# Expert work in 39 sorted units of 256 slot rows, seven of them placed ahead of the last routing

## The chip, the cores and the metric

The kernel runs on one NeuronCore of a Trainium2 chip. The metric is the device time of one execution in microseconds (us), the median of 3 runs.

## The reference, cut to what matters

```python
h = tok(x)                                  # embedding + projected STFT features, (2, 2048, 256)
h = h + local_attention(layernorm(h))       # window of 5 keys
xf = layernorm(h).reshape(4096, 256)
probs = softmax(xf @ router_w + router_b)   # 8 experts
topk_p, topk_i = top_k(probs, 2)
topk_p = topk_p / topk_p.sum(-1)
# rank of each of the 8192 assignments within its expert; kept while rank < cap = 1280
buf[expert * cap + rank] = xf[token]        # (8, 1280, 256)
hid = gelu(einsum('ecd,edf->ecf', buf, w1) + b1)    # f = 512
eo = einsum('ecf,efd->ecd', hid, w2) + b2
h = h + zeros.at[token].add(eo[slot] * topk_p)      # each token gets two rows
```

## The kernel before

Eight groups of 512 tokens go through attention; after some of them a chunk of tokens (five chunks in all, the last two of one group each) is routed: ranks by TensorE, slots by VectorE, and the rows are scattered by GpSimd into a DRAM buffer of 8 x 1280 slot rows. Matrix products split each operand into two 16-bit parts and take three products. After the last chunk the experts are done in 16 halves of 640 rows, expert by expert and with all 1280 slots, filled or not; layer 1 takes 320 columns at a time, layer 2 takes 128 rows. Each half is loaded transposed by a DMA that waits for the rows of all chunks. GpSimd adds each result tile of 128 rows to the output with an indirect DMA, and waits between experts until the earlier adds have landed, since two experts can add to the same token.

Of the kernel before, what the change touches and what calls it, by code (L numbers as in the profile page):

```python
# [33 lines left out]
P = 128  # L34
# [19 lines left out]
HS = ST // 2  # L54
HALF = HS * P
CH = HALF // 2
# [4 lines left out]
XB = 3  # L61
GB = 4
HALVES = 2 * E
# [5 lines left out]
TILES_AFTER = {1: (-1, 2), 2: (-1, 3), 4: (-1, 4), 5: (0, 0), 7: (0, 1)}  # L69
# [21 lines left out]
NCONST = C_BLOCK + TPG  # L91
# [9 lines left out]
def build(nc, ids_frames, ids_win, window, emb, proj_w, proj_b, wq, wk, wv, bqk, bv, wr, br,  # L101
          w1, b1, w2, b2, consts, frames_of, masks, out):
    with ExitStack() as ctx:
# [16 lines left out]
        meta = sb("meta", [P, HALVES, HS, META], I32)  # L120
# [34 lines left out]
        hT = carve(reg_h, 0, P, [2, 2, FT, HALF], F16)  # L155
        y = carve(reg_h, 5120, P, [2, HS, H])
        gel = carve(reg_a, 0, P, [GB, CH])
        assert 7680 <= NT * OW and 6600 + NFP * B * FR <= NT * OW
# [6 lines left out]
        xT = carve(reg_z, 0, P, [XB, 4, HALF], F16)  # L165
        metaf = meta[:, :, :, :].bitcast(F32)
        assert XB * 4 * HALF // 2 <= NG * WIN
# [80 lines left out]
        b2s = carve(reg_p, 0, P, [E, H])  # L248
# [3 lines left out]
        ranks = bank[1][:, 2 * KEYS:2 * KEYS + 8 * E]  # L252
# [51 lines left out]
        first_landed = sem("first_landed")  # L304
        hout_sent = [sem(f"hout_sent{j}") for j in range(2)]
        scattered = [sem(f"scattered{j}") for j in range(2)]
# [15 lines left out]
        def tiles_after(k, j):  # L322

            back, s = TILES_AFTER.get(j, (0, None))
            tiles = [(k + back, s)] if s is not None and k + back >= 0 else []
            if (k, j) == (HALVES - 1, 2 * FT - 1):
                tiles += [(k, s) for s in range(2, HS)]
            return tiles
# [17 lines left out]
        def _(sp):  # L346
# [16 lines left out]
            sp.dma_start(br_s[:, :], br.partition_broadcast(P)).then_inc(ld_proj, 16)  # L363
# [51 lines left out]
            for g in range(NG):  # L415
                if 4 <= g + 3 < NG:
                    spread_inverse(g + 3)
                if g == 0:
                    fill(6)
                    sp.dma_start(out[NT:NT + ST, :, :].rearrange("t p c -> (t p) c").rearrange(  # L420
                        "(p t) c -> p t c", p=P), x2w[:, 0:ST, 0:H]).then_inc(filled, 16)
                send_residual(g)
            for j in range(2):
                sp.wait_ge(hout_sent[j], 8 * NG)
            sp.dma_start(b2s, b2.partition_broadcast(P)).then_inc(ld_b2, 16)

            for c in range(len(CHUNKS)):
                sp.wait_ge(sent_low[c], 16 * len(chunk_tiles(c)))
            for k in range(HALVES):
                if k == 2:  # L430
                    for c in range(len(CHUNKS)):
                        sp.wait_ge(sent_high[c], 16 * len(chunk_tiles(c)))
                wait(sp, l1_done, 8 * (k - XB + 1))
                if k == 0:
                    sp.dma_start_transpose(out=xT[:, 0, :, 0:CH], in_=slot_x[0:CH, 0:2 * H]).then_inc(first_landed, 16)
                    sp.dma_start_transpose(out=xT[:, 0, :, CH:HALF],
                                           in_=slot_x[CH:HALF, 0:2 * H]).then_inc(landed[0], 16)
                else:
                    sp.dma_start_transpose(out=xT[:, k % XB, :, :],
                                           in_=slot_x[k * HALF:(k + 1) * HALF, 0:2 * H]).then_inc(landed[k % XB], 16)  # L440
                wait(sp, meta_landed[k % XB], 16 * (k // XB))
                sp.dma_start(meta[:, k, :, :],
                             slot_rows.bitcast(I32)[k * HALF:(k + 1) * HALF, H:H + META].rearrange(
                                 "(s p) c -> p s c", p=P)).then_inc(meta_landed[k % XB], 16)
# [3 lines left out]
        def _(pool):  # L448
            nc.gpsimd.memset(ta[:, :, :], 0.0).then_inc(t_zero, 1)
# [15 lines left out]
            def send_rows(c, side, tiles=None):  # L465

                pool.wait_ge(slots_ready, c + 1)
                for n in tiles or chunk_tiles(c):
# [6 lines left out]
            for c in range(2):  # L475
                send_rows(c, 0)
                send_rows(c, 1)
            send_rows(2, 0)
            send_rows(2, 1, chunk_tiles(2)[:4])
            send_rows(3, 0)  # L480
            send_rows(4, 0)
            send_rows(2, 1, chunk_tiles(2)[4:])
# [5 lines left out]
            for k in range(HALVES):  # L488
# [9 lines left out]
            for j in range(2):  # L498
                pool.wait_ge(scattered[j], 80 * E)
# [3 lines left out]
        def _(act):  # L503
# [158 lines left out]
            rows_high(last, chunk_tiles(last)[1:])  # L662
            residual_rows(NG - 1)


            def gelu(k, j):
                e, c, f = k // 2, j // FT, j % FT
                n = 8 * k + j
                act.wait_ge(l1_done, n + 1)
                wait(act, lo_ready, n - GB + 1)  # L670
                nc.scalar.activation(gel[:, n % GB, :], bank[n % 4][:, 0:CH], ACT.Gelu,  # L671
                                     bias=b1s[:, e, f:f + 1],
                                     scale=1.0 / (X_SCALE * W_SCALE)).then_inc(gelu_done, 1)

            def weighted(k, s):

                e, n = k // 2, HS * k + s
# [8 lines left out]
            for k in range(HALVES):  # L686
                for j in range(2 * FT):
                    gelu(k, j)
                    for tile in tiles_after(k, j):
# [4 lines left out]
        def _(dve):  # L694
# [74 lines left out]
            dve.wait_ge(ld_proj, 16 * 7)  # L769
# [133 lines left out]
            def first_choice(c):  # L903
# [6 lines left out]
                                r16[:, at_].unsqueeze(2).to_broadcast([P, n, E]), ALU.mult, ALU.mult))  # L910
                dve.wait_ge(rt_chain, done)
# [58 lines left out]
            def places(c):  # L970
# [21 lines left out]
                if c + 1 < len(CHUNKS):  # L992
# [4 lines left out]
                    done = step(copy(before_b[:, :], before[:, :]))  # L997
                    dve.wait_ge(rt_chain, done)
# [9 lines left out]
            def attend(g):  # L1008
# [25 lines left out]
            def attend_last(g):  # L1034
# [3 lines left out]
                rows_low(before_it, chunk_tiles(before_it)[4:])  # L1038
                spreads(g, range(3))
# [29 lines left out]
            dve.wait_ge(ld_b2, 16)  # L1069
            ts(b2s, b2s, X_SCALE * W_SCALE, None, ALU.mult).then_inc(b2_ready, 1)  # L1070


            def pair(k, j):
                c, f = j // FT, j % FT
                n = 8 * k + j
                if j == 0:
                    wait(dve, y_done, HS * (k - 1))
                dve.wait_ge(gelu_done, n + 1)
                cols = slice(c * CH, (c + 1) * CH)
                ts(hT[:, k % 2, 0, f, cols], gel[:, n % GB, :], X_SCALE, None, ALU.mult).then_inc(hi_ready, 1)  # L1080
                dve.wait_ge(hi_ready, n + 1)
                stt(hT[:, k % 2, 1, f, cols], gel[:, n % GB, :], X_SCALE, hT[:, k % 2, 0, f, cols],  # L1082
                    ALU.mult, ALU.subtract).then_inc(lo_ready, 1)

            def biased(k, s):

                e = k // 2
                dve.wait_ge(y_scaled, HS * k + s + 1)
                stt(y[:, k % 2, s, :], b2s[:, e, :], metaf[:, k, s, 1 + e:2 + e], y[:, k % 2, s, :],  # L1089
# [3 lines left out]
            for k in range(HALVES):  # L1093
                for j in range(2 * FT):
                    pair(k, j)
                    for tile in tiles_after(k, j):
# [4 lines left out]
        def _(pe):  # L1101
# [33 lines left out]
            pe.wait_ge(ld_proj, 16 * 7)  # L1135
# [73 lines left out]
            def scores(g):  # L1209

                pe.wait_ge(g_ready, g + 1)
                wait(pe, masked, TPG * g)
                for c in ended(g - 3):
# [69 lines left out]

            def attend(g):
# [9 lines left out]
                for c in ended(g - 1):  # L1294
                    if more:
                        rank(c)
                if more:
# [140 lines left out]
```

## Times and profile before

| | us |
|---|---|
| median of 3 runs | 444.71 (439.72 to 452.91) |
| time of the profiled execution | 440.99 |
| its span | 439.2 |
| TensorE busy | 342.0 (78%) |
| VectorE busy | 270.4 (62%) |
| ScalarE busy | 216.6 (49%) |
| GpSimd busy | 228.9 (52%) |
| mean granted TensorE clock | 0.881 of full speed |

The page shows one execution. Busy time is the sum over the whole span, so the stages have to be told apart: the span in 40 equal slices of 11 us each shows TensorE at 0 in slices 17 and 18, and at 9 from slice 20 to slice 38.

```profile
PE   3069966986983983700599999999999999999980
POOL 1033773300185563576756475655756657476662
PEclk9998995599598696555599999999999999999996
```

### The profile page before, as it was taken

What the parts mean: (1) busy time and instruction counts of PE and PEld (TensorE: products, weight loads), DVE (VectorE), ACT (ScalarE), POOL (GpSimd) and SP (SyncE); (2) the same over time, 40 slices, a digit from 0 to 9 for tenths busy, and PEclk for the clock granted to TensorE, in tenths of its full rate; (3) what the DMA queues carried; (4) which work ended last, traced back from release to release, by engine and by line L of the source; (5) the groups of instructions that cost most, each with busy time, mean ns of one, the idle gap of its engine ahead of it and who ended that gap; (6) DMA issues with size and microseconds to landing.
All of it is one profiled execution on the core that took longest, in us unless ns stands there. A gap on an engine that the chain in (4) does not pass through costs nothing.

```text
span 439.2 us, 7014 instructions
## 1 busy us (share of the span) xinstructions
PE 342.0 (78%) x2469; PEld 262.3 (60%) x2469; DVE 270.4 (62%) x793; ACT 216.6 (49%) x464; POOL 228.9 (52%) x167
## 2 busy tenths in 40 slices
PE   3069966986983983700599999999999999999980
PEld 3067434764762752400378888888888888888860
DVE  5822675356884685873166666666666666666750
ACT  3226786675573664440245455545555545554540
POOL 1033773300185563576756475655756657476662
PEclk9998995599598696555599999999999999999996
DMA  7819916997143331255989677775589777574442
GB/s 190 236 30 375 361 40 240 392 424 251 38 174 126 112 137 53 78 202 180 212 129 155 76 111 114 111 119 98 68 105 113 117 106 115 76 98 53 49 56 29
DMA packets 83496, 63.11 MB, mean 144 GB/s; under 512 B 56209, under 2 KB 77074, under 8 KB 82083
## 3 DMA queue, kind: packets, MB, share of 16 engines
q1 hardware_dynamic: 68868, 43.25, 36.1%
q0 software_dynamic: 14592, 19.41, 25.9%
q8 instruction: 20, 0.33, 0.3%
q14 instruction: 16, 0.12, 0.1%
HBM read 16.09 MB, written 36.06 MB: 119 GB/s over the span
## 4 chain that ended last, share of the span: by engine, by line
PE 59%; DVE 16%; DMA 6%; ACT 5%; issue 4%; another core or an unknown queue 3%; POOL 2%; SPq 2%; DVEq 0%; ACTq 0%; POOLq 0%
PE bank L1323 24%; PE bank L1335 23%; DMA reg_a<-inv_rows 2%; DMA con<-consts 2%; PE bank L1118 2%; DVE reg_z L1005 2%; ACT reg_a L568 2%; POOL out L494 1%; PE bank L1216 1%; PE bank L1207 1%; DMA reg_z<-slot_rows 1%; PE bank L1248 1%; PE bank L1139 1%; PE bank L1260 1%
## 5 line engine op out<-in xcount | busy, mean ns | idle before, releaser
L494 POOL DMA_INDIRECT out<-reg_h,meta x80 | 128.2, 1603 | 80.6 <-DVE reg_h L1089 59.9
L1323 PE MATMUL bank<-reg_z,w1s 128*128 128x320 f16 x768 | 119.6, 304 | 18.1 <-DMA reg_z<-slot_rows 18.1
L1335 PE MATMUL bank<-w2s,reg_h 128*128 128x256 f16 x960 | 117.6, 273 | 0.8 <-DVE reg_h L1082 0.6
L470 POOL DMA_INDIRECT slot_rows<-reg_z,slots x64 | 65.7, 1027 | 72.8 <-DVE slots L990 50.0
L1335 PEld LDWEIGHTS bank<-w2s,reg_h 128*128 128x128 f16 x960 | 93.8, 98 | 16.3 <-DVE reg_h L1082 0.9
L1323 PEld LDWEIGHTS bank<-reg_z,w1s 128*128 128x128 f16 x768 | 76.2, 99 | 44.9 <-issue 18.2
L671 ACT ACTIVATE reg_a<-bank,b1s 128x320 f32<-128x320 f32 x128 | 67.4, 528 | 42.0 <-PE bank L1323 38.2
L1080 DVE TENSOR_SCALAR reg_h<-reg_a 128x320 f16<-128x320 f32 x128 | 43.7, 342 | 45.3 <-ACT reg_a L671 30.3
L682 ACT ACTIVATE reg_h<-bank,meta 128x256 f32<-128x256 f32 x80 | 38.0, 474 | 63.5 <-PE bank L1335 47.2
L1082 DVE SCALAR_TENSOR_TENSOR reg_h<-reg_a,reg_h 128x320 f16<-128x320 f32 x128 | 63.1, 493 | 4.4
L1089 DVE SCALAR_TENSOR_TENSOR reg_h<-reg_p,meta,reg_h 128x256 f32<-128x256 f32 x80 | 38.8, 485 | 31.8 <-ACT reg_h L682 29.9
L1260 PE MATMUL bank<-ta,reg_z 98*128 98x265 f32 x64 | 25.2, 482 | 4.4 <-issue 2.2
L1262 PE MATMUL bank<-tb,reg_a 98*128 98x265 f32 x64 | 23.5, 454 | 0.0
L457 POOL TENSOR_TENSOR w1s<-reg_h,w1s 128x1024 f16<-128x1024 f32 x6 | 12.8, 2129 | 20.1 <-ACT w1s L512 20.1
L1248 PE MATMUL bank<-reg_a 128*98 128x128 f32 x64 | 12.3, 354 | 11.1 <-ACT reg_a L574 11.1
L1248 PEld LDWEIGHTS bank<-reg_a 128*98 128x98 f32 x64 | 10.6, 223 | 17.4 <-ACT reg_a L574 16.2
L1260 PEld LDWEIGHTS bank<-ta,reg_z 98*128 98x128 f32 x64 | 13.5, 234 | 9.8 <-issue 4.7
L622 ACT ACTIVATE reg_h<-bank 128x265 f32<-128x265 f32 x32 | 12.2, 382 | 12.7 <-PE bank L1262 9.2
L1118 PE MATMUL bank<-reg_a,reg_h 128*33 128x77 f32 (+1 forms) x68 | 7.2, 283 | 12.7 <-DVE reg_h L741 12.7
L1262 PEld LDWEIGHTS bank<-tb,reg_a 98*128 98x128 f32 x64 | 14.8, 231 | 3.5
L457 POOL TENSOR_TENSOR w2s<-reg_h,w2s 128x1024 f16<-128x1024 f32 x6 | 12.8, 2129 | 6.8 <-ACT w2s L512 6.8
L585 ACT ACTIVATE reg_z<-reg_h,r 128x256 f16<-128x256 f32 x32 | 14.7, 496 | 2.6 <-DVE r L894 2.6
(166 smaller groups left out, 385.1 us busy)
## 6 DMA issues: line engine op xcount, KB each, us to landing
slot_rows<-reg_z SPq DMA_DIRECT2D x8, 1360.0 KB, 10.7
reg_h<-w SPq DMA_DIRECT2D x12, 512.0 KB, 8.3
out<-reg_p SPq DMA_DIRECT2D x8, 512.0 KB
reg_w<-w SPq DMA_DIRECT2D x4, 512.0 KB, 10.5
reg_a<-inv_rows SPq DMA_DIRECT2D x8, 193.5 KB
out<-reg_z SPq DMA_DIRECT2D x1, 1280.0 KB, 17.4
out<-reg_h,meta POOLq DMA_INDIRECT x80
reg_a<-masks SPq DMA_DIRECT2D x1, 1056.0 KB, 13.0
```

The lines of the kernel that those rows point to most:

```text
L470: nc.gpsimd.indirect_dma_start(out=slot_rows, out_offset=bass.IndirectOffsetOnAxis(ap=slots[:, side, n:n + 1], axis=0), in_=x2w[:, n % RIN ...
L494: nc.gpsimd.indirect_dma_start(out=out.rearrange("t p c -> (t p) c"), out_offset=bass.IndirectOffsetOnAxis(ap=meta[:, k, s, 0:1], axis=0), ...
L671: nc.scalar.activation(gel[:, n % GB, :], bank[n % 4][:, 0:CH], ACT.Gelu, bias=b1s[:, e, f:f + 1], scale=1.0 / (X_SCALE * W_SCALE)).then_i ...
L682: nc.scalar.activation(y[:, k % 2, s, :], bank[4 + n % 4][:, 0:H], ACT.Copy, scale=metaf[:, k, s, 1 + e:2 + e]).then_inc(y_scaled, 1)
L1080: ts(hT[:, k % 2, 0, f, cols], gel[:, n % GB, :], X_SCALE, None, ALU.mult).then_inc(hi_ready, 1)
L1082: stt(hT[:, k % 2, 1, f, cols], gel[:, n % GB, :], X_SCALE, hT[:, k % 2, 0, f, cols], ALU.mult, ALU.subtract).then_inc(lo_ready, 1)
L1089: stt(y[:, k % 2, s, :], b2s[:, e, :], metaf[:, k, s, 1 + e:2 + e], y[:, k % 2, s, :], ALU.mult, ALU.add).then_inc(y_ready, 1)
L1248: mm(bank[2][0:KZ, t * P:(t + 1) * P], ut[:, t, :], prT[:, t * P:(t + 1) * P], start=(t == 0), stop=False)
L1260: mm(bank[6 + t % 2][:, 0:OW], zall[:, g, WCTX + t * P:WCTX + (t + 1) * P], ta_b, start=True, stop=False)
L1262: mm(bank[6 + t % 2][:, 0:OW], yT[:, t * P:(t + 1) * P], tb_b, start=False, stop=True).then_inc(o_done, 1)
L1323: last = mm(bank[n % 4][:, 0:CH], w1s[:, wp, e, kt, f * P:(f + 1) * P], xT[:, k % XB, 2 * xp + kt, c * CH:(c + 1) * CH], start=(kt == 0 an ...
L1335: last = mm(bank[4 + n % 4][:, 0:H], hT[:, k % 2, hp, f, s * P:(s + 1) * P], w2s[:, wp, e, f, :], start=(f == 0 and hp == 0 and wp == 0), ...
```

## The change

The slots of each expert are cut into five units of 256 rows, 40 in all; 39 positions are run, and position p holds the unit that an order computed on the chip puts there. Units with more than 128 filled rows come first, then those with fewer (one tile of 128 rows), then empty ones; the first 35 positions run two tiles of layer 2, the last four run one. The order is worked out twice: once after the first two chunks, for seven units that those chunks filled, and once after the last chunk. Row, expert and the count of adds to wait for are listed in a table that each engine reads into registers; weights and biases are addressed by the expert's register. The seven early units' work stands in each engine's program before, and between, the last steps of routing. The output adds wait by a register's count, per run of an expert's units; eight units of result buffers replace two halves. Layer 1 takes 256 columns and rotates over three banks rather than four. The biases b2 are loaded during attention, the router bias by GpSimd at the start.

```diff
+UNIT = 2 * P
+UPE = CAP // UNIT
+NU = E * UPE
+POS = (2 * TOK + E * (UNIT - 1)) // UNIT
+BOTH = ((2 * TOK + E * (P - 1)) // P) // 2
+EARLY = 7
+EARLY_CHUNKS = 2
+RY = 8
...
+        def tiles_of(p):
+            return 2 if p < BOTH else 1
+
+        def tile_number(p, s):
+            return 2 * min(p, BOTH) + max(0, p - BOTH) + s
+
+        def tiles_after(p, j):
+
+            if p == POS - 1:
+                return [(p - 1, 0), (p, 0)] if j == FT - 1 else []
+            s = {1: 0, FT - 1: 1}.get(j, 2)
+            return [(p - 1, s)] if p and s < tiles_of(p - 1) else []
+
+        units = con[0:NU, C_IOTA:C_IOTA + NU]
+
+        def unit_values(engine, column, p, low, high):
+
+            turn, count = (0, EARLY) if p < EARLY else (1, min(8, POS - p))
+            values = nc.values_load_multi_w_load_instructions(
+                table[0:1, turn, column, p:p + count], engines=[engine], min_val=low, max_val=high)[1]
+            return {p + n: value for n, value in enumerate(values)}
+
+        def new_values(p):
+            return p == 0 or (p >= EARLY and (p - EARLY) % 8 == 0)
 
...
+            def load_units(first, last):
+
+                sp.wait_ge(table_ready, 1 if last <= EARLY else 2)
+                for p in range(first, last):
+                    if new_values(p):
+                        rows = unit_values(mybir.EngineType.SP, 0, p, 0, UNIT * (NU - 1))
+                    if p < XB:
+                        sp.wait_ge(o_done, TPG * (p + 1))
+                    else:
+                        sp.wait_ge(l1_done, FT * (p - XB + 1))
+                    b = p % XB
+                    sp.dma_start_transpose(out=xT[b], in_=slot_x[bass.ds(rows[p], UNIT), 0:2 * H]
+                                           ).then_inc(landed[b], 16)
+                    wait(sp, meta_landed[b], 16 * (p // XB))
+                    sp.dma_start(meta[:, p, :, :],
+                                 slot_rows.bitcast(I32)[bass.ds(rows[p], UNIT), H:H + META].rearrange(
+                                     "(s p) c -> p s c", p=P)).then_inc(meta_landed[b], 16)
 
...
-            send_rows(3, 1)
-            send_rows(4, 1)
             for j in range(2):
                 pool.wait_ge(hout_sent[j], 8 * NG)
 
-            for k in range(HALVES):
-                pool.wait_ge(meta_landed[k % XB], 16 * (k // XB + 1))
-                for j in range(2):
-                    wait(pool, scattered[j], 80 * (k // 2))
-                for s in range(HS):
-                    pool.wait_ge(y_ready, HS * k + s + 1)
+            for p in range(POS):
+                if p in (0, EARLY):
+                    pool.wait_ge(table_ready, 1 if p < EARLY else 2)
+                due_seen = pool.value_load(table[0:1, 0 if p < EARLY else 1, 2, p:p + 1], min_val=16,
+                                           max_val=16 + 32 * POS)
+                pool.wait_ge(scattered, due_seen)
+                pool.sem_inc(run_open, 1)
+                pool.wait_ge(meta_landed[p % XB], 16 * (p // XB + 1))
+                for s in range(tiles_of(p)):
+                    pool.wait_ge(y_ready, tile_number(p, s) + 1)
                     nc.gpsimd.indirect_dma_start(
                         out=out.rearrange("t p c -> (t p) c"),
-                        out_offset=bass.IndirectOffsetOnAxis(ap=meta[:, k, s, 0:1], axis=0),
-                        in_=y[:, k % 2, s, :], in_offset=None, compute_op=ALU.add).then_inc(scattered[k % 2], 16)
-            for j in range(2):
-                pool.wait_ge(scattered[j], 80 * E)
+                        out_offset=bass.IndirectOffsetOnAxis(ap=meta[:, p, s, 0:1], axis=0),
+                        in_=y[:, p % RY, s, :], in_offset=None, compute_op=ALU.add).then_inc(scattered, 16)
+            pool.wait_ge(scattered, 16 + 16 * tile_number(POS, 0))
 
...
+            def gelu(p, j):
+                n = FT * p + j
                 act.wait_ge(l1_done, n + 1)
                 wait(act, lo_ready, n - GB + 1)
-                nc.scalar.activation(gel[:, n % GB, :], bank[n % 4][:, 0:CH], ACT.Gelu,
-                                     bias=b1s[:, e, f:f + 1],
+                nc.scalar.activation(gel[:, n % GB, :], bank[(0, 2, 3)[n % 3]][:, 0:UNIT], ACT.Gelu,
+                                     bias=b1s[:, bass.ds(expert[p], 1), j:j + 1].rearrange("p e f -> p (e f)"),
                                      scale=1.0 / (X_SCALE * W_SCALE)).then_inc(gelu_done, 1)
 
-            def weighted(k, s):
-
...
+            def weighted(p, s):
+
+                n = tile_number(p, s)
                 if s == 0:
-                    act.wait_ge(meta_landed[k % XB], 16 * (k // XB + 1))
-                    wait(act, scattered[k % 2], 80 * e)
+                    act.wait_ge(meta_landed[p % XB], 16 * (p // XB + 1))
+                    if p >= RY:
+                        act.wait_ge(run_open, p - RY + UPE + 1)
                 act.wait_ge(y_done, n + 1)
-                nc.scalar.activation(y[:, k % 2, s, :], bank[4 + n % 4][:, 0:H], ACT.Copy,
-                                     scale=metaf[:, k, s, 1 + e:2 + e]).then_inc(y_scaled, 1)
+                nc.scalar.activation(y[:, p % RY, s, :], bank[4 + n % 4][:, 0:H], ACT.Copy,
+                                     scale=metaf[:, p, s, 1:META][:, bass.ds(expert[p], 1)]).then_inc(y_scaled, 1)
...
+            expert = {}
+            for p in range(POS):
+                if new_values(p):
+                    act.wait_ge(table_ready, 1 if p < EARLY else 2)
+                    expert.update(unit_values(mybir.EngineType.Activation, 1, p, 0, E - 1))
+                for j in range(FT):
+                    gelu(p, j)
+                    if (p, j) == (0, 1):
+                        rows_high(last, chunk_tiles(last)[2:])
+                    if (p, j) == (0, 3):
+                        residual_rows(NG - 1)
+                    for tile in tiles_after(p, j):
                         weighted(*tile)
 
...
+            def order_of(turn):
+
+                dve.wait_ge(rt_chain, rt_steps[0])
+                done = step(tt(under, key, con[0:NU, C_ID:C_ID + NU], ALU.mult))
+                dve.wait_ge(rt_chain, done)
+                done = step(red(mine, under, AX.X, ALU.add))
+                dve.wait_ge(rt_chain, done)
+                done = step(tt(run_key, mine, con[0:NU, C_INSIDE:C_INSIDE + 1], ALU.subtract))
+                step(tt(under, key, mine.to_broadcast([NU, NU]), ALU.is_lt))
+                dve.wait_ge(rt_chain, done)
+                done = step(tt(run_under, key, run_key.to_broadcast([NU, NU]), ALU.is_lt))
+                dve.wait_ge(rt_chain, done)
+                step(red(place, under, AX.X, ALU.add))
+                done = step(red(run_place, run_under, AX.X, ALU.add))
+                dve.wait_ge(rt_chain, done)
+                step(ts(due, run_place, 32.0, 16.0, ALU.mult, ALU.add))
+                done = step(ts(due_late, run_place, 16.0, 16.0 + 16.0 * BOTH, ALU.mult, ALU.add))
+                if turn == 0:
+                    done = step(ts(early_sign, place.to_broadcast([NU, NU]), float(EARLY), -64.0, ALU.is_lt, ALU.mult))
+                dve.wait_ge(rt_chain, done)
+                done = step(tt(due, due, due_late, ALU.min))
+                dve.wait_ge(rt_chain, done)
+                tt(turns, units, place.to_broadcast([NU, NU]), ALU.is_equal).then_inc(order_ready, 1)
...
+            def order_early():
+
+                have = totals.unsqueeze(2).to_broadcast([NU, E, UPE])
+                dve.wait_ge(totals_done, 1)
+                tt(under.rearrange("u (e j) -> u e j", j=UPE), have, of_units(C_FULL), ALU.is_ge).then_inc(totals_read, 1)
+                dve.wait_ge(totals_read, 1)
+                step(stt(key, under, -64.0, units, ALU.mult, ALU.add))
+                order_of(0)
...
+            def order_late():
+
+                have = totals.unsqueeze(2).to_broadcast([NU, E, UPE])
+                dve.wait_ge(totals_done, 2)
+                step(tt(under.rearrange("u (e j) -> u e j", j=UPE), have, of_units(C_MORE), ALU.is_lt))
+                tt(run_under.rearrange("u (e j) -> u e j", j=UPE), have, of_units(C_SOME), ALU.is_lt).then_inc(totals_read, 1)
+                dve.wait_ge(totals_read, 2)
+                done = step(tt(under, under, run_under, ALU.add))
+                dve.wait_ge(rt_chain, done)
+                done = step(stt(key, under, 64.0, units, ALU.mult, ALU.add))
+                dve.wait_ge(rt_chain, done)
+                step(tt(key, key, early_key, ALU.add))
+                order_of(1)
...
+            def copy_table(turn):
+
+                dve.wait_ge(listed_done, turn + 1)
+                if turn == 0:
+                    step(copy(early_key, flags))
+                copy(table[0:1, turn, :, :].rearrange("o c u -> o (c u)"), listed).then_inc(table_ready, 1)
...
+                if g == 5:
+                    order_early()
+                if g == 6:
+                    copy_table(0)
...
                 row_weights(c)
                 rows_low(before_it, chunk_tiles(before_it)[4:])
...
-            row_weights(last)
-            rows_low(last, chunk_tiles(last)[:1])
-            places(last)
-            rows_low(last, chunk_tiles(last)[1:])
...
+            expert = {}
+            for p in range(POS):
+                if new_values(p):
+                    dve.wait_ge(table_ready, 1 if p < EARLY else 2)
+                    expert.update(unit_values(mybir.EngineType.DVE, 1, p, 0, E - 1))
+                for j in range(FT):
+                    pair(p, j)
+                    if (p, j) == (0, 1):
+                        row_weights(last)
+                        rows_low(last, chunk_tiles(last)[:1])
+                        dve.wait_ge(totals_done, 2)
+                        places(last)
+                    if (p, j) == (0, 3):
+                        rows_low(last, chunk_tiles(last)[1:])
+                    if (p, j) == (1, 1):
+                        order_late()
+                    if (p, j) == (2, 1):
+                        copy_table(1)
+                    for tile in tiles_after(p, j):
                         biased(*tile)
 
...
+            def count_late():
+
+                tiles = chunk_tiles(len(CHUNKS) - 1)
+                pe.wait_ge(counts_ready, len(CHUNKS))
+                mm(totals, ones_b[:, 0:NU], before_b[:, :], start=True, stop=False)
+                for n in tiles:
+                    last = mm(totals, ones_b[:, 0:NU], counts[:, n, :], start=False, stop=(n == tiles[-1]))
+                last.then_inc(totals_done, 1)
+
+            def list_units(turn):
+
+                pe.wait_ge(order_ready, turn + 1)
+                pe.wait_ge(ranks_read, 3 if turn == 0 else len(CHUNKS))
+                if turn == 0:
+                    mm(flags, early_sign[:, :], con[0:NU, C_ID:C_ID + NU], start=True, stop=True)
+                for n, column in enumerate((con[0:NU, C_ROW:C_ROW + 1], con[0:NU, C_EXPERT:C_EXPERT + 1], due[:, :])):
+                    last = mm(listed[:, n * NU:(n + 1) * NU], column, turns[:, :], start=True, stop=True)
+                last.then_inc(listed_done, 1)
...
                     scores(g + 1)
+                if not more:
+                    list_units(0)
                 residual(g, range(TPG - 1))
                 for c in ended(g - 1):
                     if not more:
...
+            def layer1(p, j):
+                n = FT * p + j
+                if j == 0:
+                    pe.wait_ge(landed[p % XB], 16 * (p // XB + 1))
+                wait(pe, gelu_done, n - 2)
                 for kt in range(2):
                     for wp, xp in ((0, 0), (0, 1), (1, 0)):
-                        last = mm(bank[n % 4][:, 0:CH], w1s[:, wp, e, kt, f * P:(f + 1) * P],
-                                  xT[:, k % XB, 2 * xp + kt, c * CH:(c + 1) * CH],
+                        last = mm(bank[(0, 2, 3)[n % 3]][:, 0:UNIT],
+                                  w1s[:, wp, bass.ds(expert[p], 1), kt, j * P:(j + 1) * P].rearrange("p e c -> p (e c)"),
+                                  xT[p % XB][:, 2 * xp + kt, :],
...
+            def layer2(p, s):
+
+                n = tile_number(p, s)
+                pe.wait_ge(lo_ready, FT * (p + 1))
                 wait(pe, y_scaled, n - 3)
                 for f in range(FT):
                     for hp, wp in ((0, 0), (0, 1), (1, 0)):
-                        last = mm(bank[4 + n % 4][:, 0:H], hT[:, k % 2, hp, f, s * P:(s + 1) * P],
-                                  w2s[:, wp, e, f, :],
+                        last = mm(bank[4 + n % 4][:, 0:H], hT[:, p % 2, hp, f, s * P:(s + 1) * P],
+                                  w2s[:, wp, bass.ds(expert[p], 1), f, :].rearrange("p e c -> p (e c)"),
                                   start=(f == 0 and hp == 0 and wp == 0), stop=(f == FT - 1 and hp == 1))
                 last.then_inc(y_done, 1)
 
...
+            pe.wait_ge(hc_ready, NT)
+            expert = {}
+            for p in range(POS):
+                if new_values(p):
+                    pe.wait_ge(table_ready, 1 if p < EARLY else 2)
+                    expert.update(unit_values(mybir.EngineType.PE, 1, p, 0, E - 1))
+                for j in range(FT):
+                    layer1(p, j)
+                    if (p, j) == (0, 2):
+                        rank(len(CHUNKS) - 1)
+                        count_late()
+                    if (p, j) == (2, 1):
+                        list_units(1)
+                    for tile in tiles_after(p, j):
                         layer2(*tile)
 
```

## Rows read from the trace of the kernel before

**Rows 1.** Busy us of each engine by stretch, granted clock, DMA share, GB/s

```profile
184.00:190.00 6.00, 1.09 (x3) 0.34 (x1) 5.24 (x29) 2.38 (x6) 4.49 (x5) 0.50 0.46 163
190.00:196.00 6.00, 0.43 (x6) 0.31 (x6) 5.28 (x27) 3.55 (x9) 4.47 (x6) 0.50 0.50 175
196.00:202.00 6.00, 0.00 (x0) 0.00 (x0) 2.77 (x11) 0.00 (x0) 3.04 (x4) 0.50 0.84 290
202.00:208.00 6.00, 0.00 (x0) 0.00 (x0) 1.23 (x1) 0.00 (x0) 4.78 (x5) 0.50 0.26 95
208.00:214.00 6.00, 0.55 (x3) 0.35 (x4) 0.00 (x0) 0.00 (x0) 4.71 (x5) 0.50 0.91 189
```

**Rows 2.** Chain that ended last, expert stage: start us, us, what

```profile
418.06 1.31 PE bank L1335 x12
419.37 1.64 PE bank L1323 x12
```

**Rows 3.** GpSimd's output adds, 300 to 430 us, by line

```profile
L494 POOL DMA_INDIRECT out<-reg_h,meta x51 | 82.1, 1610 | 49.3 <-DVE reg_h L1089 36.0 <-issue 7.1 <-DMA out<-reg_h,meta 6.1
```

More of the change, by code:

```diff
@@ L60 @@
 KEX = 2 * WCTX
-XB = 3
+XB = 8
 GB = 4
-HALVES = 2 * E
 RING = 16
@@ L90 @@
 C_BLOCK = C_PAD + ST
-NCONST = C_BLOCK + TPG
+C_FULL = C_BLOCK + TPG
+C_MORE = C_FULL + NU
+C_SOME = C_MORE + NU
+C_ROW = C_SOME + NU
+C_EXPERT = C_ROW + 1
+C_INSIDE = C_EXPERT + 1
+NCONST = C_INSIDE + 1
 def wait(eng, sem, value):
@@ L119, in build @@
         base_b = sb("base_b", [P, E], BF16)
-        meta = sb("meta", [P, HALVES, HS, META], I32)
+        meta = sb("meta", [P, POS, 2, META], I32)
+        key, early_key, under, run_under, turns, early_sign = (sb(n, [NU, NU])[:, :] for n in (
+            "key", "early_key", "under", "run_under", "turns", "early_sign"))
+        mine, run_key, place, run_place, due, due_late = (sb(n, [NU, 1])[:, :] for n in (
+            "mine", "run_key", "place", "run_place", "due", "due_late"))
+        table = sb("table", [1, 2, 3, NU], I32)
         tri_b = sb("tri_b", [P, P], BF16)
@@ L154, in build @@
         hc = reg_h[:, :].rearrange("p (t c) -> p t c", c=OW)
[L155 to L158, printed above, removed]
+        hT = carve(reg_h, 0, P, [2, 2, FT, UNIT], F16)
+        y = carve(reg_h, 2 * FT * UNIT, P, [RY, 2, H])
+        gel = carve(reg_a, 0, P, [GB, UNIT])
+        assert 2 * FT * UNIT + RY * 2 * H <= 24 * OW
         zall = carve(reg_z, 0, KZ, [NG, WIN])
@@ L164, in build @@
         x2 = carve(reg_z, NG * WIN, P, [RING, 2 * ROW], F16)
-        xT = carve(reg_z, 0, P, [XB, 4, HALF], F16)
+        xT = [carve(reg_z, 2 * UNIT * b, P, [4, UNIT], F16) for b in range(XB)]
         metaf = meta[:, :, :, :].bitcast(F32)
-        assert XB * 4 * HALF // 2 <= NG * WIN
+        assert 2 * UNIT <= WIN and XB == NG
         stage = [carve(reg_w, 2 * FF * n, P, [2 * FF]) if n < 2 else
@@ L247, in build @@
         hout = carve(reg_p, 0, P, [2, TPG, H])
-        b2s = carve(reg_p, 0, P, [E, H])
+        b2s = carve(reg_w, 0, P, [E, H])
         bank = [ctx.enter_context(nc.psum_tensor(f"bank{i}", [P, 512], F32)) for i in range(8)]
         bank_s = [bank[0], bank[1]]
-        ranks = bank[1][:, 2 * KEYS:2 * KEYS + 8 * E]
+        at_ = 2 * KEYS + 8 * E
+        ranks = bank[1][:, 2 * KEYS:at_]
+        totals = bank[1][0:NU, at_:at_ + E]
+        flags = bank[1][0:NU, at_ + E:at_ + E + NU]
+        listed = bank[1][0:1, at_ + E + NU:at_ + E + 4 * NU]
+        assert at_ + E + 4 * NU <= 512
         slot_rows = nc.dram_tensor("slot_rows", [E * CAP + 2 * TOK, ROW], F32, kind="Internal").ap()
@@ L303, in build @@
         meta_landed = [sem(f"meta_landed{j}") for j in range(XB)]
-        first_landed = sem("first_landed")
+        scattered, run_open = sem("scattered"), sem("run_open")
+        before_ready, totals_done, totals_read, order_ready, listed_done, table_ready = (sem(n) for n in (
+            "before_ready", "totals_done", "totals_read", "order_ready", "listed_done", "table_ready"))
         hout_sent = [sem(f"hout_sent{j}") for j in range(2)]
-        scattered = [sem(f"scattered{j}") for j in range(2)]
         iota_f = con[:, C_IOTA:C_IOTA + P]
@@ L320, in chunk_of @@
             return next(c for c in range(len(CHUNKS)) if n in chunk_tiles(c))
[L322 to L328, printed above, removed]
+        def tiles_of(p):
[15 more added lines that the diff above has]
+            return p == 0 or (p >= EARLY and (p - EARLY) % 8 == 0)
         w1_v = w1.rearrange("e (k p) f -> p e k f", p=P)
@@ L421, in _ @@
                         "(p t) c -> p t c", p=P), x2w[:, 0:ST, 0:H]).then_inc(filled, 16)
+                if g == 1:
+                    sp.wait_ge(stage_free, 2 * E)
+                    sp.dma_start(b2s, b2.partition_broadcast(P)).then_inc(ld_b2, 16)
+                if g == NG - 2:
+                    for c in range(EARLY_CHUNKS):
+                        sp.wait_ge(sent_low[c], 16 * len(chunk_tiles(c)))
+                        sp.wait_ge(sent_high[c], 16 * len(chunk_tiles(c)))
+                    load_units(0, EARLY)
                 send_residual(g)
-            for j in range(2):
-                sp.wait_ge(hout_sent[j], 8 * NG)
-            sp.dma_start(b2s, b2.partition_broadcast(P)).then_inc(ld_b2, 16)
-            for c in range(len(CHUNKS)):
+            for c in range(EARLY_CHUNKS, len(CHUNKS)):
                 sp.wait_ge(sent_low[c], 16 * len(chunk_tiles(c)))
-            for k in range(HALVES):
[L430 to L444, printed above, removed]
+                sp.wait_ge(sent_high[c], 16 * len(chunk_tiles(c)))
+            load_units(EARLY, POS)
         @block.gpsimd
         def _(pool):
+            nc.gpsimd.dma_start(br_s[:, :], br.partition_broadcast(P)).then_inc(scattered, 16)
             nc.gpsimd.memset(ta[:, :, :], 0.0).then_inc(t_zero, 1)
@@ L463, in _, with send_rows @@
             pool.wait_ge(filled, 16 * (E + 1))
-            def send_rows(c, side, tiles=None):
+            def send_rows(c, side):
                 pool.wait_ge(slots_ready, c + 1)
-                for n in tiles or chunk_tiles(c):
+                for n in chunk_tiles(c):
                     pool.wait_ge(x_lo, n + 1)
@@ L661, in _ @@
             route_exps(last)
[L662 to L668, printed above, removed]
+            rows_high(last, chunk_tiles(last)[1:2])
+            def gelu(p, j):
+                n = FT * p + j
                 act.wait_ge(l1_done, n + 1)
                 wait(act, lo_ready, n - GB + 1)
-                nc.scalar.activation(gel[:, n % GB, :], bank[n % 4][:, 0:CH], ACT.Gelu,
-                                     bias=b1s[:, e, f:f + 1],
+                nc.scalar.activation(gel[:, n % GB, :], bank[(0, 2, 3)[n % 3]][:, 0:UNIT], ACT.Gelu,
+                                     bias=b1s[:, bass.ds(expert[p], 1), j:j + 1].rearrange("p e f -> p (e f)"),
@@ L1038, in attend_last @@
                 rows_low(before_it, chunk_tiles(before_it)[4:])
+                dve.wait_ge(ld_b2, 16)
+                ts(b2s, b2s, X_SCALE * W_SCALE, None, ALU.mult).then_inc(b2_ready, 1)
                 spreads(g, range(3))
@@ L1062, in _, with pair @@
             second_choice(last)
-            row_weights(last)
-            rows_low(last, chunk_tiles(last)[:1])
-            places(last)
-            rows_low(last, chunk_tiles(last)[1:])
[L1069 to L1075, printed above, removed]
+            def pair(p, j):
+                n = FT * p + j
                 if j == 0:
-                    wait(dve, y_done, HS * (k - 1))
+                    wait(dve, y_done, tile_number(p - 1, 0) if p > 1 else 0)
@@ L1083, in pair, with biased @@
                     ALU.mult, ALU.subtract).then_inc(lo_ready, 1)
[L1085 to L1089, printed above, removed]
+            def biased(p, s):
+                dve.wait_ge(y_scaled, tile_number(p, s) + 1)
+                stt(y[:, p % RY, s, :], b2s[:, bass.ds(expert[p], 1), :].rearrange("p e c -> p (e c)"),
+                    metaf[:, p, s, 1:META][:, bass.ds(expert[p], 1)], y[:, p % RY, s, :],
@@ L1090, in biased @@
                     ALU.mult, ALU.add).then_inc(y_ready, 1)
             dve.wait_ge(b2_ready, 1)
[L1093 to L1096, printed above, removed]
+            expert = {}
[17 more added lines that the diff above has]
+                    for tile in tiles_after(p, j):
@@ L1212, in scores @@
                 wait(pe, masked, TPG * g)
+                if g == NG - 1:
+                    pe.wait_ge(totals_read, 1)
                 for c in ended(g - 3):
@@ L1282, in rank, with count_early, attend @@
                    base_b[0:1, :].unsqueeze(1).to_broadcast([1, n, E]), start=False, stop=True).then_inc(ranks_done, 1)
+            def count_early():
+                pe.wait_ge(before_ready, EARLY_CHUNKS)
+                pe.wait_ge(masked, TPG * (NG - 1))
+                mm(totals, ones_b[:, 0:NU], before_b[:, :], start=True, stop=True).then_inc(totals_done, 1)
+            def count_late():
[13 more added lines that the diff above has]
+                last.then_inc(listed_done, 1)
+            def attend(g):
+                more, more2 = g + 1 < NG, g + 2 < NG
+                mix(g)
             def attend(g):
@@ L1296, in attend @@
                         rank(c)
+                if g == 5:
+                    count_early()
                 if more:
@@ L1340, in _ @@
             pe.wait_ge(stage_free, 2 * E)
-            for k in range(HALVES):
-                for j in range(2 * FT):
-                    layer1(k, j)
-                    for tile in tiles_after(k, j):
+            pe.wait_ge(hc_ready, NT)
[12 more added lines that the diff above has]
+                    for tile in tiles_after(p, j):
                         layer2(*tile)
@@ L1375, in constants @@
         con[KEX * t:KEX * (t + 1), C_BLOCK + t] = 1.0
+    unit = np.arange(NU)
+    con[:, C_FULL:C_FULL + NU] = UNIT * (unit % UPE + 1)
+    con[:, C_MORE:C_MORE + NU] = UNIT * (unit % UPE) + P + 1
+    con[:, C_SOME:C_SOME + NU] = UNIT * (unit % UPE) + 1
+    con[0:NU, C_ROW] = UNIT * unit
+    con[0:NU, C_EXPERT] = unit // UPE
+    con[0:NU, C_INSIDE] = unit % UPE
     con[:, C_PAD:C_PAD + ST] = TOK + np.arange(ST) + ST * np.arange(P)[:, None]
```

48 lines of the change are left out of this document (11 added, 37 removed).

## The prediction

> Where the change acts, two things bound the kernel. From 184 to 214 us TensorE does 2.1 us of work: it waits while VectorE ranks the last chunk, GpSimd scatters its rows and the first load lands [rows 1]. From there TensorE is back to back to the end, at 1.64 us for twelve matmuls of 320 columns in layer 1 and 1.31 us for twelve of 256 columns in layer 2 [rows 2].
>
> The change removes three things from that path. Seven early units are about 37 us of matmuls, which can begin when attention ends, near 187 us: about 25 us of the gap. The expert matmuls fall from 768 of layer 1 and 960 of layer 2 (105 + 105 us) to 936 + 888, all of 256 columns: 1824 x 0.109 = 199 us, 10 us less. The tail behind TensorE's last matmul, 14 us in which GpSimd works off its queue, should shrink to about 8 us with units of one tile at the end, 6 us less. Together 41 us.
>
> Against that: VectorE still has about 14 us of routing in the gap and now two sorts, beside the early units' own work, so TensorE will starve early, say 8 us. Each engine loads registers five times, say 1.5 us each, 7 us. GpSimd gets tight: 74 adds of 1.6 us with 0.3 us between them are 140 us, and some 16 runs of an expert instead of 8 each wait about 3 us for earlier adds to land, plus 39 register reads: near 200 us, as long as TensorE's work; that costs perhaps 6 us [rows 3]. Sum: 41 - 21 = 20 us.
>
> The strongest way to the other side: no row here prices an operand addressed by a register; if each of the 1824 matmuls lost 30 ns in TensorE's sequencer to form the address, the 55 us would make it about 480 us.
>
> I predict 424 us, with 405 to 442 us as the range. The chances are 0.79 for faster by over 2%, 0.11 for within 2%, and 0.10 for slower by over 2%.

## The result and the profile after

The changed kernel takes 450.15 us (median of 10 runs, 447.6 to 453.64) against 448.23 us of the kernel before (median of 10, 439.72 to 452.91). The ratio is 1.0183, interval 1.0101 to 1.0265: slower, by one to two and a half per cent, where 20 us less was forecast. Executions of the kernel before fall into a fast and a slow state, and the ratio counts the fast ones alone, so it is larger than the two medians say. Timed again on another chip, the changed kernel took 450.67 us and the ratio was 1.0212 (1.0162 to 1.0263). The profiled execution took 451.3 us, its span 449.5 us.

From the page of the changed kernel: two rows of the 40 slices (11.2 us each), and the groups of the two expert layers.

```profile
PE   3069966897983977630679979997999799979990
PEclk9998995699795685555589999999999999989996
...
L1467 PE MATMUL bank<-reg_z,w1s 128*128 128x256 f16 x936 | 120.6, 282 | 14.6 <-issue 14.6
L1480 PE MATMUL bank<-w2s,reg_h 128*128 x888 | 112.9, 277 | 6.3 <-DVE reg_h L1182 3.7
```

The number of matmuls is the forecast one, 936 + 888. But TensorE's row still has a 0, in slice 18 (the first slice is number 0), and from slice 23 on it falls to 7 in every fourth slice, where the kernel before had 9 throughout. The stretches that answer to those before [rows 1], of the changed kernel (busy us by engine, granted clock, DMA share, GB/s):

```profile
184.00:190.00 6.00, 4.33 (x14) 2.82 (x14) 5.59 (x25) 3.19 (x9) 2.21 (x3) 0.50 0.72 149
190.00:196.00 6.00, 1.77 (x9) 1.19 (x9) 5.32 (x28) 2.38 (x6) 4.74 (x5) 0.50 1.02 206
196.00:202.00 6.00, 2.37 (x12) 1.36 (x9) 3.52 (x15) 1.16 (x3) 4.52 (x5) 0.50 1.11 294
202.00:208.00 6.00, 0.00 (x0) 0.00 (x0) 0.73 (x4) 2.48 (x4) 4.48 (x6) 0.50 0.37 127
208.00:214.00 6.00, 0.05 (x1) 0.05 (x2) 0.57 (x3) 1.14 (x3) 4.43 (x5) 0.50 0.30 107
214.00:220.00 6.00, 4.60 (x29) 3.05 (x29) 3.56 (x18) 2.79 (x7) 0.00 (x0) 0.50 0.06 23
```

The early units begin inside the gap, at 194.35 us, and stop after 18 matmuls:

```profile
194.35 4.02 PE L1467 MATMUL bank<-reg_z,w1s 128*128 128x256 f16 x18 [4.23 <-issue]
```

They came 0.22 us apart, since the granted clock is 0.50 in the whole stretch, the lower of TensorE's two levels (1.2 GHz; the upper is 2.4). From 202 to 214 us TensorE does nothing and VectorE next to nothing, although it has eight short steps of routing to do. What TensorE waited for from 185 us on (us in all, times, longest):

```profile
PE bank L1391 <- issue: 15.6, 1, 15.6
PE bank L1467 <- issue: 14.6, 5, 4.2
PE bank L1480 <- DVE reg_h L1182: 3.7, 3, 3.1
PE bank L1480 <- issue: 2.6, 4, 1.1
```

The first line is the hole from 198.4 to 214 us (L1391 ranks the last chunk). The second is five waits in front of layer 1 in which nothing was due from another engine: 4.2 us before the first unit, and four of 2.4 to 2.7 us in the steady stage. The fourth line lies between 230.2 and 233.6 us, where three matmuls in a row came 0.72 us apart; GpSimd's last seven scatters had gone out back to back from 222.2 to 231.0 us:

```profile
230.79 0.27 PE bank L1480
...
231.51 0.27 PE bank L1480
...
232.22 0.28 PE bank L1480
```

One of the four waits of the steady stage, in the chain that ended last (start us, us, what):

```profile
258.19 1.31 PE bank L1480 x12
259.50 2.68 issue
262.19 1.48 PE bank L1467 x12
```

Twelve matmuls still take 1.31 us, as before [rows 2]. This wait is at a position where eight new units' numbers are loaded. The line that loads them, with its register instructions (times, ns min/median/max, first and last start):

```profile
L360 PEldq FUSED_REGOPS  x39: 146/146/165, 192.2 to 395.6; - x39
L360 PEldq SEQ_ASSERT  x39: 18/18/28, 192.4 to 395.8; - x39
...
L360 ACTq FUSED_REGOPS  x39: 147/147/691, 199.1 to 397.2; - x39
...
L360 PEldq TENSOR_LOAD <-table x5: 1488/2105/2204, 190.6 to 391.3; - x5
L360 ACTq TENSOR_LOAD <-table x5: 1482/1757/2017, 197.6 to 393.6; - x5
L360 DVEq TENSOR_LOAD <-table x5: 1491/2120/2321, 212.6 to 394.2; - x5
```

Each of these three engines makes five loads of 1.5 to 2.3 us, and then for each of the 39 values a register operation and a check of its bounds. By TensorE's records the load of the wait shown ran from 257.39 to 259.59 us, while TensorE still worked off matmuls until 259.50 us; the eight values then followed each other 0.28 us apart, 2.3 us in all, and these are what TensorE stood for.

GpSimd's output adds in the stretch shown before [rows 3]:

```profile
L536 POOL DMA_INDIRECT out<-reg_h,meta x47 | 74.1, 1576 | 57.7 <-DMA out<-reg_h,meta 24.3 <-issue 16.3 <-DVE reg_h L1188 15.7
```

GpSimd waits for earlier adds to land four times as long as before (24.3 against 6.1 us), as more runs of experts were expected to bring, but TensorE's list of waits has none that leads back to it.

### The profile page after: what moved, and what is told of

Same layout as the page of the kernel before. It is cut to its first block, busy times and chain, and to the rows that moved or that the text cites. A ratio compares the mean times of both kernels' runs of the same rounds, so it can differ in the third digit from the quotient of the medians.

```text
span 449.5 us, 9340 instructions
## 1 busy us (share of the span) xinstructions
PE 345.1 (77%) x2585; PEld 277.0 (62%) x2585; DVE 272.2 (61%) x876; ACT 219.8 (49%) x486; POOL 217.5 (48%) x162
## 4 chain that ended last, share of the span: by engine, by line
PE 57%; DVE 18%; issue 7%; ACT 5%; DMA 4%; another core or an unknown queue 4%; SPq 1%; DVEq 1%; POOL 0%; ACTq 0%; POOLq 0%
PE bank L1480 22%; PE bank L1467 21%; DMA reg_a<-inv_rows 2%; DMA con<-consts 2%; PE bank L1233 2%; DVE reg_z L1110 1%; PE bank L1322 1%; ACT reg_a L609 1%; PE bank L1377 1%; DVE reg_h L1182 1%; PE bank L1379 1%; PE bank L1357 1%; PE bank L1365 1%; PE bank L1333 1%
## 5 line engine op out<-in xcount | busy, mean ns | idle before, releaser
L536 POOL DMA_INDIRECT out<-reg_h,meta x74 | 116.5, 1575 | 94.4 <-DMA out<-reg_h,meta 39.9
L1467 PE MATMUL bank<-reg_z,w1s 128*128 128x256 f16 x936 | 120.6, 282 | 14.6 <-issue 14.6
L1480 PE MATMUL bank<-w2s,reg_h 128*128 x888 | 112.9, 277 | 6.3 <-DVE reg_h L1182 3.7
L1467 PEld LDWEIGHTS bank<-reg_z,w1s 128*128 x936 | 94.1, 101 | 30.0 <-issue 16.4
L1480 PEld LDWEIGHTS bank<-w2s,reg_h 128*128 128x128 f16 x888 | 87.9, 99 | 19.3 <-issue 8.0
L709 ACT ACTIVATE reg_a<-bank,b1s 128x256 f32<-128x256 f32 x156 | 73.1, 473 | 46.3 <-PE bank L1467 38.0
L721 ACT ACTIVATE reg_h<-bank,meta 128x256 f32<-128x256 f32 x74 | 35.0, 473 | 74.3 <-PE bank L1480 54.7
L1182 DVE SCALAR_TENSOR_TENSOR reg_h<-reg_a,reg_h 128x256 f16<-128x256 f32 x156 | 66.9, 429 | 5.4
L1188 DVE SCALAR_TENSOR_TENSOR reg_h<-reg_w,meta,reg_h 128x256 f32<-128x256 f32 x74 | 35.9, 485 | 51.3 <-ACT reg_h L721 45.8
L1180 DVE TENSOR_SCALAR reg_h<-reg_a 128x256 f16<-128x256 f32 x156 | 47.0, 301 | 23.2 <-ACT reg_a L709 12.3
L1391 PE MATMUL bank<-counts,tri_b 128*128 128x64 bf16 (+1 forms) x5 | 1.1, 224 | 20.2 <-issue 17.2
```

The source lines that it names most:

```text
L536: nc.gpsimd.indirect_dma_start(out=out.rearrange("t p c -> (t p) c"), out_offset=bass.IndirectOffsetOnAxis(ap=meta[:, p, s, 0:1], axis=0), ...
L709: nc.scalar.activation(gel[:, n % GB, :], bank[(0, 2, 3)[n % 3]][:, 0:UNIT], ACT.Gelu, bias=b1s[:, bass.ds(expert[p], 1), j:j + 1].rearran ...
L721: nc.scalar.activation(y[:, p % RY, s, :], bank[4 + n % 4][:, 0:H], ACT.Copy, scale=metaf[:, p, s, 1:META][:, bass.ds(expert[p], 1)]).then ...
L1180: ts(hT[:, p % 2, 0, j, :], gel[:, n % GB, :], X_SCALE, None, ALU.mult).then_inc(hi_ready, 1)
L1182: stt(hT[:, p % 2, 1, j, :], gel[:, n % GB, :], X_SCALE, hT[:, p % 2, 0, j, :], ALU.mult, ALU.subtract).then_inc(lo_ready, 1)
L1188: stt(y[:, p % RY, s, :], b2s[:, bass.ds(expert[p], 1), :].rearrange("p e c -> p (e c)"), metaf[:, p, s, 1:META][:, bass.ds(expert[p], 1)] ...
```

## The experiments

Two theories stood against each other. A: while GpSimd scatters routed rows back to back, the other engines' instructions come slowly, and that starves the early units. B: register loads and the order of each engine's program do it.

**Scatters one at a time.** GpSimd waits for each scatter of routed rows to land.

```diff
                         in_=x2w[:, n % RING, :], in_offset=None).then_inc((sent_low, sent_high)[side][c], 16)
+                    pool.wait_ge((sent_low, sent_high)[side][c], 16 * (n - chunk_tiles(c)[0] + 1))
```

> GpSimd waits for each scatter of routed rows to land before it issues the next; nothing else differs from the changed kernel. Theory A (while GpSimd issues these scatters back to back, 0.3 us apart, the other engines' instructions come at 0.7 us each or not at all, and that is what starves the early units between 198 and 214 us): the stretch of 12 us in which VectorE does eight short steps shrinks to about 3 us, the silence of ScalarE and VectorE of 6.5 us near 137 us goes too, and the kernel takes 432 to 440 us. Theory B (the early units are starved by program order and by the register loads in front of them): those stretches stay, and the kernel takes 448 to 458 us, since the scatters end later.

Measured: 512.03 us (505.7 to 513.91), outside both expectations. The scatters now stand 2.7 us apart, so the 64 of them end too late, and TensorE waited 33.4 us for attention's last group and 46.7 us for the late units' loads. The time therefore says nothing of either theory. Two things can be read all the same. VectorE's eight steps came at their usual distance while single scatters went on; from its timeline (start us, us, engine, line, operation; the first and the last):

```profile
229.67 0.18 DVE L981 SCALAR_TENSOR_TENSOR reg_r<-reg_r 128x32 f32<-128x32 f32 x1
...
231.01 0.19 DVE L994 TENSOR_TENSOR counts<-reg_r 128x32 bf16<-128x32 f32 x1
```

And the silence near 137 us, which theory A claimed too, moved to 162 to 171 us, grew with the scatters to 9 us and still ended when the first chunk's last one had landed: it is the wait for the ring of 16 row buffers, in both kernels, and no part of the change.

**Twenty-four scatters less.**

```diff
-            for c in range(EARLY_CHUNKS, len(CHUNKS)):
+            for c in range(4, len(CHUNKS)):
                 sp.wait_ge(sent_low[c], 16 * len(chunk_tiles(c)))
...
-            for c in range(len(CHUNKS)):
+            for c in (0, 1, 4):
                 send_rows(c, 0)
                 send_rows(c, 1)
```

> The scatters of the third and fourth chunk's rows (24 of 64) are left out, so those rows' slots keep their padding; all matmuls, loads and output adds are still done. Theory A: VectorE's eight steps after 200 us take 3 us instead of 12, TensorE goes on with the early units near 206 us instead of 214, and the kernel takes 437 to 442 us; the silence near 137 us, which lies in an earlier chunk's scatters, stays. Theory B: VectorE's steps are no faster, TensorE goes on at 212 us or later, 447 us or more.

Measured: 440.49 us (438.89 to 445.17), ratio to the kernel before 1.0068 (1.0032 to 1.0104), in theory A's range. The eight steps on VectorE's timeline, first of the changed kernel (with the idle time before each, and what ended it), then without the 24 scatters:

```profile
200.82 0.18 DVE L980 SCALAR_TENSOR_TENSOR reg_r<-reg_r 128x32 f32<-128x32 f32 x1
204.83 0.18 DVE L982 TENSOR_REDUCE reg_r<-reg_r 128x4 f32<-128x32 f32 x1 [3.83 <-remote]
206.22 0.19 DVE L984 TENSOR_TENSOR reg_r<-reg_r 128x32 f32<-128x32 f32 x1 [1.21 <-issue]
...
211.13 0.19 DVE L991 TENSOR_TENSOR reg_r<-reg_r 128x32 f32<-128x32 f32 x1 [2.62 <-remote]
212.54 0.19 DVE L993 TENSOR_TENSOR counts<-reg_r 128x32 bf16<-128x32 f32 x1 [1.22 <-issue]
```

```profile
198.33 0.18 DVE L980 SCALAR_TENSOR_TENSOR reg_r<-reg_r 128x32 f32<-128x32 f32 x1
...
199.67 0.19 DVE L993 TENSOR_TENSOR counts<-reg_r 128x32 bf16<-128x32 f32 x1
```

The same eight steps take 11.9 us and 1.5 us. The busy time of a step is the same; what grows is the time between them, mostly to multiples of some 0.7 us, and ScalarE's register instructions last 0.69 us in that stretch instead of 0.15 (the 691 in the load's line above). The seven early loads run in both kernels, so they alone are not the cause. TensorE's wait in front of the ranks falls from 15.6 to 2.9 us:

```profile
PE bank L1391 <- DVE counts L993: 2.9, 1, 2.9
```

Theory A holds for this hole, in so far as the scatters make it. The run takes away GpSimd's instructions and their transfers together, so it doesn't tell which of the two slows the others.

**The order as constants.** No engine loads it into registers; the lists ORDER_R, ORDER_E and ORDER_D stand at the head of the program.

```diff
...
-            values = nc.values_load_multi_w_load_instructions(
-                table[0:1, turn, column, p:p + count], engines=[engine], min_val=low, max_val=high)[1]
+            values = (ORDER_R, ORDER_E)[column][p:p + count]
...
-                due_seen = pool.value_load(table[0:1, 0 if p < EARLY else 1, 2, p:p + 1], min_val=16,
-                                           max_val=16 + 32 * POS)
+                due_seen = ORDER_D[p]
```

> The order of the units, their rows and the counts that the adds wait for are written into the program as constants, the same values that the chip computes from these inputs; the order is still computed and its table written, but no engine loads it into registers. Theory A: TensorE's four gaps of 2.4 to 2.7 us in the expert stage and the 1.6 us at half clock behind one of them go, about 12 us, but the starved stretch from 198 to 213 us stays apart from some 3 us of loads: 434 to 440 us. Theory B: the starved stretch goes as well, and the kernel takes 425 to 432 us.

Measured: 433.39 us (432.89 to 435.13), ratio 0.9892 (0.9874 to 0.991): just below theory A's range. TensorE's waits from 185 us on:

```profile
PE bank L1481 <- DVE reg_h L1183: 10.3, 1, 10.3
PE bank L1392 <- DVE counts L994: 8.7, 1, 8.7
PE bank L1468 <- issue: 2.7, 4, 0.9
```

The five loads' waits are gone (the 2.7 us left are short ones near 232 us, as in the changed kernel), and from 260 to 420 us TensorE is full again, 159.90 busy us of 160 against 150.14 in the changed kernel. The starved stretch is still there, in two parts of 8.7 and 10.3 us. So there are two costs, and not one.

**The changed kernel again**, on the chip of the next two runs.

> The changed kernel as it is, timed on the same chip as the next two and beside the kernel before. Both theories: 447 to 452 us, 1.5 to 3% above a kernel before at 438 us; the eight short steps of VectorE near 200 us again take about 12 us.

Measured: 450.67 us (450.13 to 451.38), ratio 1.0212 as told above. The slow steps were there again, though the eight took 7.5 us and not the 12 us expected; others behind them were slow up to 216 us.

**Both cuts at once**, the constants' diff and the scatters' diff together.

> Both earlier cuts at once: the order as constants, and the scatters of the third and fourth chunk's rows (24 of 64) left out, so those slots keep their padding. If register loads (17 us alone) and slow instructions beside the scatters (10 us alone) are separate costs, they add up: 421 to 427 us, TensorE's idle time between the first early matmul and the steady stage under 8 us. If they are one cost, seen twice, the kernel stays at 430 to 434 us.

Measured: 422.17 us (421.61 to 423.62), ratio 0.9573 (0.9519 to 0.9627), 28.5 us below the changed kernel on the same chip. TensorE's waits from 185 us on:

```profile
PE bank L1392 <- DVE counts L994: 6.4, 1, 6.4
PE bank L1468 <- issue: 2.7, 4, 1.5
...
PE bank L1481 <- DVE reg_h L1183: 2.3, 3, 1.3
```

The time lies where two separate costs add up. The changed kernel was not timed beside the two single cuts: by the ratios to the kernel before they are worth 14 us (constants) and 6 us (scatters), and both at once 28 us, so the two costs at least add up. The idle time of TensorE after the first early matmul, 11.4 us in all by its records, is more than the 8 us expected.

**TensorE alone with constants.** Its list stands at the head of the program.

```diff
...
-                    expert.update(unit_values(mybir.EngineType.PE, 1, p, 0, E - 1))
+                    expert.update(enumerate(ORDER_E))
```

> Only TensorE gets the experts' numbers as constants; the other engines load them into registers as in the changed kernel. If TensorE's own loads are the cost (four gaps of 2.4 to 2.7 us, the half clock behind them, and the load in front of the first unit), 13 us go: 434 to 438 us. If the loads of ScalarE and VectorE, which stand at the same positions, hold TensorE up as much, its gaps come back as waits behind them: 443 to 449 us.

Measured: 444.23 us (439.92 to 449.17), 6.4 us below the changed kernel on the same chip, in the second range. TensorE's waits from 185 us on:

```profile
PE bank L1481 <- DVE reg_h L1183: 11.1, 7, 9.1
PE bank L1392 <- DVE counts L994: 9.5, 1, 9.5
PE bank L1468 <- ACT reg_a L710: 5.1, 4, 1.4
```

The last line is new: at the four positions at which TensorE no longer loads, it waits up to 1.4 us for ScalarE, which still does. Freeing one engine gives only part of it back.

## Why the prediction was wrong

The main cause: TensorE stands idle for 32 us inside the expert work, where the forecast allowed 21 us, and two things make most of this time. Reading the order of the units into registers holds up all engines, and the early units stand in a stretch in which VectorE and ScalarE hardly move while GpSimd scatters rows. With the order as constants and 24 of 64 scatters left out the kernel took 422.17 us, against 450.67 us of the changed kernel on the same chip: 28.5 us less.

Forecast was 20 us less than before, measured were about 9 us more, so 29 us were missing. That the two costs come to nearly the same is chance: the forecast had itself allowed 15 us for them, 8 us for starving early units and 7 us for register loads. Where the rest went shows in the stretch from the first to the last expert matmul, first of the kernel before, then of the changed one (us, busy us and count of TensorE first, granted clock third from the end):

```profile
213.45:426.62 213.17, 212.35 (x1728) 169.92 (x1728) 142.06 (x335) 105.91 (x208) 131.33 (x85) 0.99 0.71 103
194.35:438.14 243.79, 211.58 (x1841) 182.78 (x1841) 152.06 (x448) 112.48 (x239) 136.08 (x96) 0.92 0.63 98
```

| us, profiled executions (span 439.2 and 449.5) | forecast | measured |
|---|---|---|
| expert work begins earlier | 25 less | 19.1 less |
| time that TensorE works in it | 10 less | 0.8 less |
| time that TensorE stands in it | 21 more | 31.4 more |
| tail behind the last matmul | 6 less | 1.2 less |
| sum | 20 less | 10.3 more |

- **What bounds the kernel (right).** TensorE is still back to back in the expert stage, wherever it isn't made to wait and has the full clock: twelve matmuls of 256 columns take 1.31 us before and after.
- **Fewer matmuls are 10 us less (the count right, the time wrong).** 936 and 888 matmuls of 256 columns were run, which at 0.109 us each are 199 us instead of 210. But TensorE worked 211.6 us on them and 17 small ones of the routing, nearly as long as before (212.4). By the trace's clock records 90 of the matmuls ran at the lower clock, 0.50, at about twice the time, 59 of them before 226.5 us, when the clock rose; in the kernel before 22 did, until 219 us. The forecast priced every early matmul at 0.109 us, though the clock granted in the gap was 0.50 in the trace of the kernel before too: a term that it left out without a reason.
- **Early units fill 25 us of the gap (wrong, the largest miss).** They began at 194.35 us and not at 187: attention ended 5.0 us later (190.1 against 185.1 us; which of the change's additions did that was not isolated), and the first register load came behind it, 4.2 us. After 18 matmuls TensorE stood for 15.6 us. At 221.7 us it had issued 36 matmuls of expert work, and the kernel before also had issued 36 by then, so the early start was worth nothing. Eight chained steps of VectorE, the last chunk's second choices, stand in its program ahead of the first early unit's work; they took 11.9 us. With the 24 scatters around them left out they took 1.5 us and the hole 2.9 us. Even with the constants as well, TensorE had issued only 85 expert matmuls by 213.45 us, where the kernel before begins: 9 us' worth at the full clock, not 25. The forecast counted VectorE's busy time there, 14 us of work, and allowed 8 us; the busy time was small and the time between instructions was not.
- **Registers cost 7 us (mechanism right, mis-sized).** Five loads at 1.5 us were reckoned, a price that no row of the kernel before gave. TensorE's waits at the five loads are 14.6 us: 4.2 us in front of the first unit and four holes of 2.4 to 2.7 us in its steady stage. Each load took 1.5 to 2.3 us, and each of its seven or eight values another 0.28 us on TensorE; in the hole near 259.5 us the load lay behind matmuls still in work, and it was the values, which the forecast had left out, that TensorE stood for. With constants everywhere the kernel took 433.39 us, some 17 us less; that run was on another chip than 450.67, and the kernel before was 438.03 us there and 441.49 here, so this share is known to about 3 us (by the ratios it is 14). Constants on TensorE alone gave 6.4 us back, since at the same four positions TensorE then waited up to 1.4 us for ScalarE.
- **GpSimd gets tight, 6 us (wrong).** It waited longer for earlier adds to land (24.3 against 6.1 us between 300 and 430 us), but no wait of TensorE led to it. That the eight units of result buffers took it up is likely; no run tested it.
- **The tail shrinks by 6 us (wrong).** From TensorE's last matmul to the end it is 11.4 us instead of 12.6 (the forecast had read 14). The last add starts at 440.41 us in the changed kernel, 2.3 us behind that matmul; most of the tail lies behind the adds, and the change doesn't touch that.
- **The way to the other side (did not happen).** If every matmul lost 30 ns to forming an address, the kernel was to take 480 us. TensorE's sequencer does run 624 register operations for layer 1, median 46 ns, but they hide behind the matmuls, which kept their 0.109 us.

What stays open is why instructions are slow beside the scatters. The slowness doesn't fill a run of scatters: in the changed kernel it began 11 us after the run of 20 (188.0 to 213.65 us), in the kernel with constants about 13 us after its run, and it was over 0.5 us behind the last scatter in the one and 3 us behind it in the other. Nor does every run show it: between 119 and 141 us sixteen scatters went back to back, and VectorE's steps there came at their usual 0.2 to 0.3 us until 135.5 us, when it had to wait for row buffers to come free. In the kernel before, which has no early loads, the same slowness shows for 3.6 us, from 196.5 to 200.1 us, behind a run of twelve scatters that ended at 198.15 us; TensorE and ScalarE had nothing to do there, so it cost little.

The Trainium skill, in "Runtime: NRT & Kernel Launch", section "Instruction fetch mechanics", gives about 200 ns per register for a sequencer's loads from HBM. This table lies in SBUF, and loads of seven or eight values took 1.5 to 2.3 us, 0.2 to 0.3 us per value, so the trace comes near the figure; the 0.28 us per value for unpacking and checking come on top of it.

## What to carry to other kernels

Work that is moved into a gap starts as soon as the last engine of its chain reaches it in program order: look at what stands ahead of it on every engine, and at the time from one instruction to the next there, not at the busy time. A sorted order costs its reading as well as its sorting, on every engine that follows it and at the same moment; loading all values once in a stretch where TensorE waits anyway, or fewer of them per load in front of slack, is what these runs suggest to try, and neither was tried. Before a gap is counted as free, ask what still runs in it, and at which clock: here it was GpSimd's scatters, and TensorE's matmuls took twice their time there.

## What the runs showed of the hardware

While GpSimd issued 20 scatters back to back (188.0 to 213.65 us), instructions of ScalarE and VectorE came mostly 0.7 us or a multiple apart from 199 us on, though their own durations on VectorE did not change; with 24 scatters left out the same steps came 0.22 us apart. Behind the next run, of seven scatters (222.2 to 231.0 us), three of TensorE's matmuls came 0.72 us apart. Matmuls with operands addressed by a register came 0.109 us apart at the full clock, the same as with fixed addresses, and 0.22 us at the lower one.
